# Band mask of a windowed attention: mask matmuls replaced by eight contraction rows and 32x32 triangles

## Chip, cores and metric

The kernel runs on one core of one Trainium2 chip. The metric is the time of one execution in microseconds (us) of device time; less is better. Three runs of the kernel before gave a median of 1679.41 us.

## The reference, cut to what matters

Two layers, each an attention-like block and a feed-forward block, over 4 sequences of 1024 tokens with 128 channels. The change is in the first layer's attention: 16 heads of 8 channels, and each token attends to tokens at a distance of at most 64.

```python
def _L0_attn_ref(x, Wqkv, bqkv, Wout, bout):
    H, WS = (16, 128)
    DH = D // H
    HALF = WS // 2
    ...
    scores = jnp.einsum('bhid,bhjd->bhij', q, k) * scale
    idx = jnp.arange(n)
    band = jnp.abs(idx[:, None] - idx[None, :]) <= HALF
    scores = jnp.where(band[None, None], scores, neg)
    attn = jax.nn.softmax(scores, axis=-1)
    out = jnp.einsum('bhij,bhjd->bhid', attn, v)
    ...
x = x + _L0_attn_ref(xn, ...) + _L0_ffn_ref(xn, ...)
xn = _layernorm(x, axis=-1)
x = x + _L1_attn_ref(xn, ...) + _L1_ffn_ref(xn, ...)
```

The other blocks (a mixture of eight experts, a state-space scan, a feed-forward with quantised operands) are untouched.

## The kernel before

Every engine has its own hand-written instruction stream, and semaphores order them. The work on the four sequences is staged: after a setup (weights, masks, constants) come sections C (projections and convolutions), M (experts of one sequence, scan of the sequence before) and T, separated by barriers in which all five engines take part. `sections` at line 194 is the order: C M T for the first sequence, then C M T for each next one, with work of two sequences in a section. Parameter `b0` is the sequence whose first layer is computed, `b1` the one whose second layer is. There are four T sections with attention; in the first `b1` is None, in the other three the second layer's feed-forward of the sequence before is woven in.

In a T section the 16 heads are four sets of four heads (`s` = 0 to 3), and a set is eight tiles of 128 queries (`i`). A tile of scores is 128 queries by 256 keys for each of four heads, which fills two PSUM banks; tiles take banks 0 and 1 or 2 and 3 in turn.

- First pass, `scores_q` (line 964): queries on the partitions. For each head, one matmul makes the raw scores (line 971, contraction over 73 rows: nine products of bf16 pieces and one row for the padding) and one adds the band mask (line 972: the identity times `mask_q`, 128 rows by 256 columns). VectorE takes each row's maximum from PSUM (`maxima`, line 1369), and TensorE may write a bank pair again only when its maximum has been taken (semaphore `max_r`).
- The negated maxima are split into three bf16 pieces, turned by TensorE (`turn_max`), written to DRAM and read back into three rows of `qs` (SyncE, lines 356 and 359), so that they are part of the second contraction.
- Second pass, `scores_k` (line 1052): keys on the partitions. For each head one mask matmul (line 1057, 256 columns) and two score matmuls of 128 columns (line 1059, 76 rows). ScalarE exponentiates the tile from PSUM (`probs`, line 694). `values` (line 1062) then multiplies by the values: eight fp32 matmuls of 9 output rows, written to the partition groups 0, 32, 64 and 96 (line 1073; each is two instructions in the trace). TensorE's order is `scores_k(i + 1)`, then `values(i)`.
- The order of the passes is (lines 1092 to 1096): first passes of sets 0 and 1, second passes of sets 0 and 1, then the same for sets 2 and 3, then the output projection (line 1103).
- With `b1`, the first pass of set 0 also computes the gate matmuls of the second layer (lines 978, 984, 989, with VectorE's 1378 and 1382), and that of set 2 its down projection (lines 996, 1005, 1007).
- `qs` and `ks` hold two sets. SyncE loads sets 2 and 3 inside T (`stack`, line 286, 18 DMAs a set): set 2 when the last `values` of set 0 is done, set 3 when that of set 1 is done and set 2 has landed. The first pass of set 2 waits for its landing (line 1012).

In the setup GpSimd builds the masks and then fills `ks` with zeros and makes two constant rows (lines 428 to 434); SyncE, after the loads of the experts' weights, waits for them (`rowset`, line 269), copies them into `qs` and `ks` with ten DMAs (lines 273 to 276), waits for the landing and goes to the first barrier (line 190).

The contraction rows are numbered by four constants:

```python
R_VALID = 9 * DH
R_MAX = R_VALID + 1
K_QK = R_VALID + 1
K_ALL = R_MAX + 3
```

Of the kernel before, what the change touches and what calls it, by code (L numbers as in the profile page):

```python
# [8 lines left out]
BF16 = mybir.dt.bfloat16  # L9
I32 = mybir.dt.int32  # L10
U32 = mybir.dt.uint32
ALU = mybir.AluOpType
# [3 lines left out]
P = 128  # L16
B, N = 4, 1024
# [4 lines left out]
NPAD = N + 2 * BAND  # L22
SETS = 4
HPS = HEADS // SETS
# [4 lines left out]
NEG = -1.0e30  # L29

R_VALID = 9 * DH
R_MAX = R_VALID + 1
K_QK = R_VALID + 1
K_ALL = R_MAX + 3


def program(nc, x, Wqkv, bqkv, Wout, bout, wr, w1, w2, W_in, conv_k, conv_b, W_x, W_dt, b_dt, A_log, Dp, W_out,
# [7 lines left out]
    with ExitStack() as ctx:  # L45
        def sb(name, shape, dt=F32, where=ctx):
            return where.enter_context(nc.sbuf_tensor(name, shape, dt))
# [19 lines left out]
        identb = sb("identb", [P, P], BF16)  # L67
# [81 lines left out]
        with ExitStack() as sec:  # L149
            st1 = [sb(f"st1_{i}", [P, 6, P], F32, sec) for i in range(STAGES)]  # L150
            st2 = [sb(f"st2_{i}", [P, F], F32, sec) for i in range(STAGES)]
            stg_s = sb("stg_s", [P, 6, P], F32, sec)
            std_s = sb("std_s", [P, F], F32, sec)
            wr_s = sb("wr_s", [3 * EXPERTS, P], F32, sec)
            tw = sb("tw", [P, 6 * P], F32, sec)
            am_w = sb("am_w", [P, 48], F32, sec)
            ri_w = sb("ri_w", [P, 48], F32, sec)
            al_s = sb("al_s", [P, 2, NST], F32, sec)
            win_x = sb("win_x", [P, DI], F32, sec)
            conv_s = sb("conv_s", [P, TAPS, DI], F32, sec)  # L160
            wdt_in = sb("wdt_in", [P, 2, DTR], F32, sec)
            wdt_s = sb("wdt_s", [DTR, DI], F32, sec)
            winT = sb("winT", [P, 2, P], F32, sec)
            wdtT = sb("wdtT", [DTR, 2, P], F32, sec)
            rows = sb("rows", [1, NPAD], BF16, sec)
            ones_row = sb("ones_row", [1, NPAD], BF16, sec)

        ps = ctx.enter_context(nc.psum_tensor("ps", [P, 8, 512], F32))

# [87 lines left out]
        def _(sp):  # L257
# [8 lines left out]
                sp.dma_start(d[0:96, 5, :], w1[e, F + 256:2 * F, :]).then_inc(S["st_in"][e % STAGES], 16)  # L266
                sp.dma_start(st2[e % STAGES][:, :], w2[e]).then_inc(S["st_in"][e % STAGES], 16)

            sp.wait_ge(S["rowset"], 3)
            sp.wait_ge(S["pad"], 2)  # L270
            for s in range(2):
                k3 = ks[s]
# [1 line left out]
                sp.dma_start(k3[R_VALID:R_VALID + 1, :, :], rows[0:1, :].unsqueeze(1).broadcast_to([1, HPS, NPAD])).then_inc(S["rowdma"], 16)  # L274
                for j in range(3):
                    sp.dma_start(k3[R_MAX + j:R_MAX + j + 1, :, :], ones_row[0:1, :].unsqueeze(1).broadcast_to([1, HPS, NPAD])).then_inc(S["rowdma"], 16)
            sp.wait_ge(S["rowdma"], 16 * 5 * 2)

            def stack(a, s):

# [102 lines left out]
        def _(pool):  # L383
# [48 lines left out]
            pool.wait_ge(S["rowset"], 2)  # L432
            pool.memset(rows[:, 0:BAND], NEG)
            pool.memset(rows[:, BAND + N:NPAD], NEG).then_inc(S["rowset"], 1)

            for name, k in CREDIT.items():
                pool.sem_inc(S[name], k)
# [306 lines left out]
        def _(pe):  # L744
# [143 lines left out]
            def M(b0, b1):  # L888
# [71 lines left out]
                for s in range(4):  # L960
                    down(2 * EXPERTS - 1, s)

            def T(b0, b1, ahead):
                def scores_q(s, i):

                    if b0 is None:
                        return
                    pe.wait_ge(S["max_r"], nth("max_r", (b0 * SETS + s) * TILES + i - 2))
                    for h in range(HPS):
                        o = bank(2 * (i % 2) + h // 2)[:, (h % 2) * 256:(h % 2) * 256 + 256]  # L970
                        pe.matmul(o, qs[s % 2][0:K_QK, h, i * P:(i + 1) * P], ks[s % 2][0:K_QK, h, i * P:(i + 2) * P], start=True, stop=False)  # L971
                        t = pe.matmul(o, identb[:, :], mask_q[:, :], start=False, stop=True)  # L972
                    t.then_inc(S["s1_p"], 1)

                def gate_turn(i):
                    f = b1 * TILES + i
# [69 lines left out]
                def second_pass(s):  # L1046

                    if b0 is None:
                        return
                    base = (b0 * SETS + s) * TILES  # L1050

                    def scores_k(i):
                        pe.wait_ge(S["p_r"], nth("p_r", base + i - 2))
                        for h in range(HPS):
                            o = bank(2 * (i % 2) + h // 2)[:, (h % 2) * 256:(h % 2) * 256 + 256]
                            q = qs[s % 2][0:K_ALL, h, i * P:(i + 1) * P]
                            pe.matmul(o, identb[:, :], mask_k[:, :], start=True, stop=False)  # L1057
                            for j in range(2):
                                t = pe.matmul(o[:, j * P:(j + 1) * P], ks[s % 2][0:K_ALL, h, (i + j) * P:(i + j + 1) * P], q, start=False, stop=(j == 1))  # L1059
                        t.then_inc(S["s2_p"], 1)  # L1060

                    def values(i):

                        o = bank(4 + i // 4)
                        if i % 4 == 0:
                            if s % 2 == 0:
                                pe.wait_ge(S["nmT_r"], nth("nmT_r", b0 * SETS + s + 1))
                            pe.wait_ge(S["o_c"], nth("o_c", (b0 * SETS + s) * 2 + i // 4 - 2))
                            pe.matmul(o, identb[:, :], zerob[:, :].unsqueeze(1).broadcast_to([P, 4, P]), start=True, stop=True, skip_group_check=True)
                        pe.wait_ge(S["p_r"], nth("p_r", base + i))  # L1070
                        for j in range(2):
                            for h in range(HPS):
                                t = pe.matmul(o[32 * h:32 * h + DH + 1, (i % 4) * P:(i % 4 + 1) * P], vaug[:, i + j, s * HPS + h, :],  # L1073
                                              pt[i % 2][:, h, j, :], start=False, stop=(j == 1), skip_group_check=True)
                        t.then_inc(S["pv_p"], 1)

                    pe.wait_ge(S["mp_in"], (b0 * SETS + s + 1) * 16)
                    pe.wait_ge(S["max_r"], nth("max_r", (b0 * SETS + s // 2 * 2 + 1) * TILES + TILES - 1))
                    if b1 is not None and s == 0:
                        pe.wait_ge(S["hb_r"], nth("hb_r", b1 * TILES + TILES - 1))  # L1080
                    if b1 is not None and s == 2:
                        pe.wait_ge(S["hqT_r"], nth("hqT_r", b1 * TILES + TILES - 1))
                        pe.wait_ge(S["res_r"], nth("res_r", b1 * TILES + TILES - 1))
                    scores_k(0)
                    for i in range(TILES):
                        if i + 1 < TILES:
                            scores_k(i + 1)
                        if i == 0 and s % 2 == 0:
                            turn_max(s + 1)
                        values(i)  # L1090
# [377 lines left out]

SIGNALS = (
    "std0_r", "std1_r", "xn0_r", "xn1_r", "link0", "link1", "dBu0_r", "dBu1_r", "ln0", "ln1", "q_scale",  # L1470
    "q_round", "den_r", "g_p", "a_p", "cc_p", "settled", "section", "h_s", "st_tr", "rowset",
    "pad", "rowdma", "stack_in", "x_in", "hi_r", "mid_r", "lo_r", "b_out", "part_out", "nmT_r", "mp_out", "mp_in", "pv_p",
    "res_r", "o_out", "cst", "x1_r", "hc_r", "yy_r", "y_r", "q_over", "q_done", "w_in", "a_neg",
    "st_cp", "wg_t", "wg_c", "xnT1_p", "xnT1_r", "xnT_p", "xnT_r", "conv_p", "u_r", "qk_p",
# [25 lines left out]
```

## Time and profile before

| | us |
|---|---|
| median of three runs | 1679.41 (1673.42 to 1681.12) |
| profiled execution, its own time | 1671.59 |
| span of the profiled execution | 1669.7 |
| TensorE busy | 1335.8 (80% of the span) |
| VectorE busy | 1199.0 (72%) |
| ScalarE busy | 749.9 (45%) |
| GpSimd busy | 638.1 (38%) |

The profiled execution is one run under the profiler; its own time is 1.9 us longer than its span. Busy times of TensorE come from modelled ends: matmuls overlap, so that the distance from one start to the next, not the duration of one, tells what a matmul takes of the engine. A share of busy time over the whole span says little about one stage; the four T sections lie at about 210 to 323, 557 to 688, 927 to 1059 and 1292 to 1424 us of the span.

### The profile page before, as it was taken

The page shows a single profiled execution, that of the slowest core. Times are in us where ns is not written, and L with a number is a line of the kernel's source. Part 1 is how long each engine was busy: PE and PEld are TensorE (multiplying, and loading weights), DVE is VectorE, ACT ScalarE, POOL GpSimd, SP SyncE. Part 2 cuts the span into 40 slices and gives each one's busy share as a digit, 9 for nine tenths or more (in the row PEclk, how much of TensorE's full clock was granted, in tenths as well). Part 3 has the DMA queues.
Part 4 walks back from the last instruction along what each step waited for, and adds up shares of the span by engine and source line. Part 5 has one row for each costly group of instructions (what it writes and reads, how often), then busy time and mean ns, then how long its engine had stood idle before and what let it go on. Part 6 is the DMA issues. An engine that isn't in the chain of part 4 may idle for free.

```text
span 1669.7 us, 26485 instructions
## 1 busy us (share of the span) xinstructions
PE 1335.8 (80%) x8790; PEld 826.5 (50%) x8790; DVE 1199.0 (72%) x2253; ACT 749.9 (45%) x1033; POOL 638.1 (38%) x524
## 2 busy tenths in 40 slices
PE   4599987988878888988877788979887888845564
PEld 3256655733444667634444567625444676412224
DVE  2334366458999875559999775659999874479974
ACT  3222132467657143566655143466654334243321
POOL 4000000007989140018988040029887130056523
PEclk9699999999999999999999899989999999979996
DMA  6120002014111021023110030022110030022200
GB/s 157 58 50 1 1 24 52 2 39 127 57 45 32 15 48 28 10 78 98 52 45 20 17 54 23 20 99 71 53 45 14 4 58 16 1 76 65 62 0 13
DMA packets 54753, 72.27 MB, mean 43 GB/s; under 512 B 8292, under 2 KB 25596, under 8 KB 54564
## 3 DMA queue, kind: packets, MB, share of 16 engines
q1 hardware_dynamic: 49456, 68.40, 15.5%
q10 hardware_dynamic: 5156, 2.12, 0.5%
q8 instruction: 73, 1.20, 0.3%
q14 instruction: 68, 0.56, 0.1%
HBM read 61.36 MB, written 9.04 MB: 42 GB/s over the span
## 4 chain that ended last, share of the span: by engine, by line
PE 50%; DVE 24%; issue 10%; ACT 8%; DMA 4%; SPq 2%; POOL 1%; ACTq 1%; DVEq 1%; POOLq 0%
PE ps L900 11%; DVE hs L1304 9%; PE ps L913 6%; PE ps L794 3%; DVE hc L1316 3%; DVE negmax L1369 3%; PE ps L1057 3%; PE ps L1073 3%; DMA ks<-parts_d 3%; PE ps L1059 3%; PE ps L971 3%; PE ps L972 2%; PE ps L1103 2%; DVE x L1290 2%; PE ps L802 2%
## 5 line engine op out<-in xcount | busy, mean ns | idle before, releaser
L468 POOL TENSOR_TENSOR dBu<-du,bs 128x512 f32<-128x512 f32 x256 | 324.9, 1274 | 256.1 <-DMA bs<-b_d 212.9
L900 PE MATMUL ps<-xnT,w1T 128*128 128x512 f32 (+1 forms) x768 | 384.9, 620 | 33.9 <-ACT sa L660 14.5
L1304 DVE TENSOR_TENSOR_SCAN hs<-ps,carry,dBu 128x512 f32<-128x512 f32 x256 | 319.7, 1265 | 23.3 <-ACT ps L668 12.0
L668 ACT ACTIVATE ps<-delta,A_s 128x512 f32<-128x512 f32 x256 | 173.3, 688 | 212.0 <-DVE hs L1304 211.4
L913 PEld LDWEIGHTS ps<-w2T,hT 128*128 128x128 f32 (+1 forms) x1536 | 195.9, 199 | 120.5 <-issue 69.0
L913 PE MATMUL ps<-w2T,hT 128*128 128x128 f32 (+1 forms) x1536 | 204.7, 285 | 46.4 <-DVE x L1290 46.4
L458 POOL TENSOR_TENSOR y<-y,hc 128x512 f32<-128x512 f32 x168 | 212.9, 1268 | 26.0 <-DVE hc L1316 26.0
L900 PEld LDWEIGHTS ps<-xnT,w1T 128*128 128x128 f32 (+1 forms) x768 | 130.9, 188 | 151.7 <-issue 114.2
L441 POOL COPY x<-x 128x1024 f32<-128x1024 f32 x4 | 4.1, 1037 | 492.5 <-DVEq L190 492.5
L1279 DVE TENSOR_TENSOR hT<-sa,ps 128x512 f32<-128x512 f32 (+1 forms) x192 | 129.3, 673 | 78.4 <-PE ps L900 56.7
L1369 DVE TENSOR_REDUCE negmax<-ps 128x4 f32<-128x1024 f32 x128 | 153.7, 1222 | 39.4 <-PE ps L972 38.3
L694 ACT ACTIVATE pt<-ps 128x1024 f32<-128x1024 f32 x128 | 130.0, 1022 | 114.8 <-PE ps L1059 114.8
L1316 DVE TENSOR_TENSOR hc<-hs,ps 128x512 f32<-128x512 f32 x256 | 171.0, 668 | 2.9 <-PE ps L935 0.7
L660 ACT ACTIVATE sa<-ps 128x512 f32<-128x512 f32 (+1 forms) x192 | 109.1, 594 | 133.0 <-PE ps L900 132.5
L971 PE MATMUL ps<-ks,qs 73*128 73x256 bf16 x512 | 125.6, 282 | 20.4 <-DVE negmax L1369 13.9
L1057 PE MATMUL ps<-mask_k,identb 128*128 128x256 bf16 x512 | 124.5, 279 | 10.7 <-issue 5.5
L925 PE MATMUL ps<-bcp,sel 96*128 96x512 bf16 x128 | 51.1, 399 | 95.7 <-DVE hc L1316 90.6
L972 PE MATMUL ps<-mask_q,identb 128*128 128x256 bf16 x512 | 125.1, 281 | 0.2 <-issue 0.2
L1059 PE MATMUL ps<-qs,ks 76*128 76x128 bf16 x1024 | 124.0, 221 | 0.0
L1421 DVE STREAM_TRANSPOSE turned<-att 128x512 f32<-128x512 f32 x32 | 22.8, 711 | 124.7 <-ACT att L718 115.1
L1059 PEld LDWEIGHTS ps<-qs,ks 76*128 76x128 bf16 x1024 | 101.8, 99 | 7.8
L925 PEld LDWEIGHTS ps<-bcp,sel 96*128 96x128 bf16 x128 | 12.5, 98 | 186.9 <-DVE hc L1316 178.7
(228 smaller groups left out, 1933.9 us busy)
## 6 DMA issues: line engine op xcount, KB each, us to landing
bs<-b_d SPq DMA_DIRECT2D x128, 256.0 KB, 3.3
qs<-parts_d SPq DMA_DIRECT2D x144, 64.0 KB
ks<-parts_d SPq DMA_DIRECT2D x144, 64.0 KB
parts_d<-part SPq DMA_DIRECT2D x8, 768.0 KB, 3.6
st<-in_L_ffn_w SPq DMA_DIRECT2D x16, 128.0 KB, 5.6
x_in<-in_L_attn_x SPq DMA_DIRECT2D x4, 512.0 KB, 4.2
out<-res SPq DMA_DIRECT2D x4, 512.0 KB, 3.2
st<-in_L_ffn_w SPq DMA_DIRECT2D x8, 176.0 KB, 5.9
```

Of the source, the lines that this page charges most:

```text
L458: pool.tensor_tensor(y[g][:, :], hc[g][0][:, :] if n_ == 1 else y[g][:, :], hc[g][n_ % 2][:, :], ALU.add)\
L468: pool.tensor_tensor(dBu[g][n_ % 2][:, :], du[:, g, tb * HALF:(tb + 1) * HALF], bs[n_ % RING][:, :], ALU.mult)\
L668: act.activation(decay_bank(g), delta[:, g, tb * HALF:(tb + 1) * HALF], ACT.Exp, scale=A_s[:, g, n_:n_ + 1]).then_inc(S["dA_r"], 1)
L900: pe.matmul(bank((2, 6)[k % 2] if gate else k % 2)[0:m, :], w1T[:, k // 3, gate * F + f0:gate * F + f0 + m], xnT[:, BAND + tb * HALF:BAND ...
L913: t = pe.matmul(bank(3)[:, s * P:(s + 1) * P], hT[e % 2][0:m, c, s * P:(s + 1) * P], w2T[0:m, e, c, :], start=(c == 0), stop=(c == 2))
L971: pe.matmul(o, qs[s % 2][0:K_QK, h, i * P:(i + 1) * P], ks[s % 2][0:K_QK, h, i * P:(i + 2) * P], start=True, stop=False)
L972: t = pe.matmul(o, identb[:, :], mask_q[:, :], start=False, stop=True)
L1057: pe.matmul(o, identb[:, :], mask_k[:, :], start=True, stop=False)
L1059: t = pe.matmul(o[:, j * P:(j + 1) * P], ks[s % 2][0:K_ALL, h, (i + j) * P:(i + j + 1) * P], q, start=False, stop=(j == 1))
L1304: dve.tensor_tensor_scan(hs[g][:, :], decay_bank(g), dBu[g][n_ % 2][:, :], carry[:, g, n_:n_ + 1], ALU.mult, ALU.add).then_inc(S["h_s"], 1)
L1316: dve.tensor_tensor(hc[g][n_ % 2][:, :], hs[g][:, :], bank(4), ALU.mult).then_inc(S["hc_r"], 1)
L1369: dve.tensor_reduce(negmax[:, i, :], bank(2 * (i % 2), 2).rearrange("p (h k) -> p h k", h=HPS), AX.X, ALU.max, negate=True).then_inc(S["ma ...
```

## The change

The mask is taken apart in blocks of 32 queries by 32 keys. Blocks that lie wholly outside the band are masked inside the score contraction: eight more rows (`R_BAND`), in which `band_k` marks the key's 32-block (modulo eight) and `band_q` holds -1e30 where a query's block and that key block are too far apart. The blocks that the band's edges cut are those on the diagonals of the two 128x128 halves of a tile; only for them a triangle is added, by `triangles`: eight matmuls for a tile, each with a 32x32 piece of the identity in row group and column group `b`, and 128 moving columns (two heads, two halves, 32 columns). The four mask matmuls of 256 columns in either pass go. The contraction grows from 73 to 81 rows in the first pass and from 76 to 84 in the second. In the setup GpSimd makes the three band tensors after the rows, and SyncE copies them with four more DMAs.

```diff
-R_MAX = R_VALID + 1
-K_QK = R_VALID + 1
+R_BAND = R_VALID + 1
+R_MAX = R_BAND + 8
+K_QK = R_MAX
 K_ALL = R_MAX + 3
+SUB = 32
...
-            sp.wait_ge(S["rowset"], 3)
+            sp.wait_ge(S["rowset"], 6)
...
+                sp.dma_start(qs[s][R_BAND:R_BAND + 8, :, :], band_q[:, :].unsqueeze(1).broadcast_to([8, HPS, N])).then_inc(S["rowdma"], 16)
+                sp.dma_start(k3[R_BAND:R_BAND + 8, :, :], band_k[:, 0:NPAD].unsqueeze(1).broadcast_to([8, HPS, NPAD])).then_inc(S["rowdma"], 16)
-            sp.wait_ge(S["rowdma"], 16 * 5 * 2)
+            sp.wait_ge(S["rowdma"], 16 * 7 * 2)
...
+            pool.memset(band_k[:, :], 0.0).then_inc(S["band"], 1)
+            pool.memset(band_q[:, :], NEG).then_inc(S["band"], 1)
+            pool.memset(band_t[:, :], NEG).then_inc(S["band"], 1)
+            pool.wait_ge(S["band"], 3)
+            pool.affine_select(out=by_sub(band_k), in_=by_sub(band_k), compare_op=ALU.not_equal, fill=1.0, base=0,
+                               pattern=[[0, 5], [1, 8], [0, SUB]], channel_multiplier=-1).then_inc(S["rowset"], 1)
...
+            pool.tensor_tensor(band_q[:, :], band_q[:, :], band_t[:, :], ALU.add).then_inc(S["rowset"], 2)
...
+            def triangles(mask, i):
+
+                for k in range(2):
+                    for b in range(0, P, SUB):
+                        o = bank(2 * (i % 2) + k)[b:b + SUB, :].rearrange("p (h j c) -> p h j c", h=2, j=2)[:, :, :, b:b + SUB]
+                        m = mask[b:b + SUB, :].rearrange("p (j c) -> p j c", j=2)[:, :, b:b + SUB].unsqueeze(1).broadcast_to([SUB, 2, 2, SUB])
+                        t = pe.matmul(o, identb[b:b + SUB, b:b + SUB], m, start=False, stop=True, skip_group_check=True)
+                return t
...
-                        pe.matmul(o, qs[s % 2][0:K_QK, h, i * P:(i + 1) * P], ks[s % 2][0:K_QK, h, i * P:(i + 2) * P], start=True, stop=False)
-                        t = pe.matmul(o, identb[:, :], mask_q[:, :], start=False, stop=True)
-                    t.then_inc(S["s1_p"], 1)
+                        pe.matmul(o, qs[s % 2][0:K_QK, h, i * P:(i + 1) * P], ks[s % 2][0:K_QK, h, i * P:(i + 2) * P], start=(h % 2 == 0), stop=True,
+                                  skip_group_check=True)
+                    triangles(mask_q, i).then_inc(S["s1_p"], 1)
...
-                            pe.matmul(o, identb[:, :], mask_k[:, :], start=True, stop=False)
                             for j in range(2):
-                                t = pe.matmul(o[:, j * P:(j + 1) * P], ks[s % 2][0:K_ALL, h, (i + j) * P:(i + j + 1) * P], q, start=False, stop=(j == 1))
-                        t.then_inc(S["s2_p"], 1)
+                                pe.matmul(o[:, j * P:(j + 1) * P], ks[s % 2][0:K_ALL, h, (i + j) * P:(i + j + 1) * P], q, start=(h % 2 + j == 0), stop=True,
+                                          skip_group_check=True)
+                        triangles(mask_k, i).then_inc(S["s2_p"], 1)
```

On TensorE, one tile of the second pass (`scores_k`, then `values` of the tile before) stands in the kernel before as follows; L1057 is the mask, L1059 the scores, L1073 the values.

```order
L1057 MATMUL ps<-mask_k,identb 128x256
L1059 MATMUL ps<-qs,ks 128x128 x2
L1057 MATMUL ps<-mask_k,identb 128x256
L1059 MATMUL ps<-qs,ks 128x128 x2
L1057 MATMUL ps<-mask_k,identb 128x256
L1059 MATMUL ps<-qs,ks 128x128 x2
L1057 MATMUL ps<-mask_k,identb 128x256
L1059 MATMUL ps<-qs,ks 128x128 x2
L1073 MATMUL ps<-pt,vaug 9x128 x8
```

Two such tiles in the changed kernel, where L1093 is the scores, L995 the triangles and L1108 the values:

```order
L1093 MATMUL ps<-qs,ks 128x128 x8
L995 MATMUL ps<-mask_k,identb 32x4x32 x8
L1108 MATMUL ps<-pt,vaug 9x128 x8
L1093 MATMUL ps<-qs,ks 128x128 x8
L995 MATMUL ps<-mask_k,identb 32x4x32 x8
L1108 MATMUL ps<-pt,vaug 9x128 x8
```

The eight score matmuls of a tile now follow each other directly, and the eight small matmuls stand between them and the values. A tile of the first pass likewise goes from four pairs of L971 and L972 to four score matmuls (L1006) and eight triangles.

On GpSimd, in the setup, these rows come in after the constant rows (L441 is the last of those) and before GpSimd's first work of a section (L467):

```order
L441 MEMSET rows 1x64
L446 MEMSET band_k 8x1280
L447 MEMSET band_q 8x1024
L448 MEMSET band_t 8x1024
L450 AFFINE_SELECT band_k<-band_k 8x1280
L452 AFFINE_SELECT band_q<-band_q 8x1024
L454 AFFINE_SELECT band_t<-band_t 8x1024
L457 AFFINE_SELECT band_q<-band_q 8x1024
L460 TENSOR_TENSOR band_q<-band_q,band_t 8x1024
L467 COPY x<-x 128x1024
```

SyncE's ten copies of rows, and four more, now stand behind all of these.

## Rows read from the trace of the kernel before

**Rows 1.** Timeline, second pass: start us, length us, engine, instruction, count [idle before].
```profile
592.45 0.28 PE L1057 MATMUL ps<-mask_k,identb 128*128 128x256 bf16 x1
...
593.25 0.28 PE L1059 MATMUL ps<-qs,ks 76*128 76x128 bf16 x2
...
593.46 0.63 PE L1073 MATMUL ps<-pt,vaug 128*9 128x128 f32 x16
...
593.56 1.02 ACT L694 ACTIVATE pt<-ps 128x1024 f32<-128x1024 f32 x1 [0.54 <-PE ps L1059]
...
594.01 0.28 PE L1057 MATMUL ps<-mask_k,identb 128*128 128x256 bf16 x1
```

**Rows 2.** Windows of L1073 alone: length; PE busy (count running), weight loads; clock; DMA.
```profile
593.40:593.56 0.16, 0.10 (x4) 0.11 (x8) 1.00 0.00 0
593.56:593.67 0.11, 0.11 (x8) 0.11 (x7) 1.00 0.00 0
```

**Rows 3.** Timeline, TensorE: values, then full-size fp32 matmuls.
```profile
680.24 0.62 PE L1073 MATMUL ps<-pt,vaug 128*9 128x128 f32 x16 [0.56 <-ACT pt L694]
680.80 1.38 PE L1103 MATMUL ps<-wout_s,att 128*128 128x128 f32 x10
```

**Rows 4.** Timeline, VectorE: first pass without other work (set 2, first T section).
```profile
263.38 9.50 DVE L1369 TENSOR_REDUCE negmax<-ps 128x4 f32<-128x1024 f32 x8
```

**Rows 5.** Timeline, first passes with second-layer work: set 0 (VectorE), then set 2 (TensorE).
```profile
558.06 1.22 DVE L1369 TENSOR_REDUCE negmax<-ps 128x4 f32<-128x1024 f32 x1 [1.72 <-PE ps L972]
...
560.25 1.23 DVE L1369 TENSOR_REDUCE negmax<-ps 128x4 f32<-128x1024 f32 x1
...
625.47 0.27 PE L971 MATMUL ps<-ks,qs 73*128 73x256 bf16 x1
...
626.36 0.61 PE L1005 MATMUL ps<-wo_s,u 128*128 128x128 f32 x4
...
627.81 0.27 PE L971 MATMUL ps<-ks,qs 73*128 73x256 bf16 x1
```

**Rows 6.** Timeline, second T section: last values of set 1, loads of sets 2 and 3, next pass.
```profile
601.85 3.03 SPq L286 DMA_DIRECT2D qs<-parts_d  x9
...
614.60 0.62 PE L1073 MATMUL ps<-pt,vaug 128*9 128x128 f32 x16 [0.56 <-ACT pt L694]
...
617.81 3.02 SPq L286 DMA_DIRECT2D qs<-parts_d  x9
...
617.91 0.90 PE L996 MATMUL ps<-ident,hb 128*128 128x128 f32 x3 [2.69 <-DMA ks<-parts_d]
```

**Rows 7.** Timeline, setup: GpSimd and SyncE's queue.
```profile
4.72 0.40 POOL L407 TENSOR_SCALAR_AFFINE_SELECT mask_q<-mask_q 128x256 bf16<-128x256 bf16 x1
...
5.63 0.29 POOL L411 TENSOR_SCALAR_AFFINE_SELECT mask_k<-mask_k 128x128 bf16<-128x128 bf16 x1
...
19.31 1.05 POOL L431 MEMSET ones_row<- 1x1152 bf16 x1
...
20.50 0.14 POOL L434 MEMSET rows<- 1x64 bf16 x1
...
21.82 0.76 SPq L273 DMA_DIRECT2D qs<-ones_row  x1
...
26.30 1.79 SPq L276 DMA_DIRECT2D ks<-ones_row  x3
```

**Rows 8.** Page, part 5: a GpSimd product of two tensors.
```profile
L468 POOL TENSOR_TENSOR dBu<-du,bs 128x512 f32<-128x512 f32 x256 | 324.9, 1274 | 256.1 <-DMA bs<-b_d 212.9
```

**Rows 9.** Waits of SyncE, 0 to 60 us: total us, times, longest.
```profile
SPq L186 <- ACTq L190: 10.5, 1, 10.5
```

**Rows 10.** Windows: PE busy (count), weight loads, DVE, ACT, POOL; granted clock; DMA.
```profile
1490.00:1550.00 60.00, 31.63 (x75) 11.63 (x75) 58.93 (x92) 20.06 (x29) 36.77 (x29) 1.00 0.26 66
577.00:586.00 9.00, 6.69 (x56) 4.68 (x56) 8.61 (x8) 1.00 (x1) 0.00 (x0) 1.00 0.03 9
616.40:623.20 6.80, 5.29 (x25) 4.72 (x26) 6.49 (x9) 0.53 (x2) 4.17 (x3) 0.50 0.37 68
```

More of the change, by code:

```diff
@@ L166, in program @@
             ones_row = sb("ones_row", [1, NPAD], BF16, sec)
+            band_q = sb("band_q", [8, N], BF16, sec)
+            band_t = sb("band_t", [8, N], BF16, sec)
+            band_k = sb("band_k", [8, N + 2 * P], BF16, sec)
         ps = ctx.enter_context(nc.psum_tensor("ps", [P, 8, 512], F32))
@@ L434, in _, with by_sub @@
             pool.memset(rows[:, BAND + N:NPAD], NEG).then_inc(S["rowset"], 1)
+            def by_sub(v):
+                return v[:, :].rearrange("r (a c w) -> r a c w", c=8, w=SUB)
+            pool.memset(band_k[:, :], 0.0).then_inc(S["band"], 1)
[4 more added lines that the diff above has]
+                               pattern=[[0, 5], [1, 8], [0, SUB]], channel_multiplier=-1).then_inc(S["rowset"], 1)
+            pool.affine_select(out=by_sub(band_q), in_=by_sub(band_q), compare_op=ALU.is_ge, fill=0.0, base=-1,
+                               pattern=[[0, 4], [1, 8], [0, SUB]], channel_multiplier=-1).then_inc(S["band"], 1)
+            pool.affine_select(out=by_sub(band_t), in_=by_sub(band_t), compare_op=ALU.is_ge, fill=0.0, base=-5,
+                               pattern=[[0, 4], [-1, 8], [0, SUB]], channel_multiplier=1).then_inc(S["band"], 1)
+            pool.wait_ge(S["band"], 5)
+            pool.affine_select(out=by_sub(band_q), in_=by_sub(band_q), compare_op=ALU.is_ge, fill=0.0, base=3,
+                               pattern=[[0, 4], [-1, 8], [0, SUB]], channel_multiplier=1).then_inc(S["band"], 1)
+            pool.wait_ge(S["band"], 6)
+            pool.tensor_tensor(band_q[:, :], band_q[:, :], band_t[:, :], ALU.add).then_inc(S["rowset"], 2)
             for name, k in CREDIT.items():
@@ L1470 @@
     "std0_r", "std1_r", "xn0_r", "xn1_r", "link0", "link1", "dBu0_r", "dBu1_r", "ln0", "ln1", "q_scale",
-    "q_round", "den_r", "g_p", "a_p", "cc_p", "settled", "section", "h_s", "st_tr", "rowset",
+    "q_round", "band", "den_r", "g_p", "a_p", "cc_p", "settled", "section", "h_s", "st_tr", "rowset",
     "pad", "rowdma", "stack_in", "x_in", "hi_r", "mid_r", "lo_r", "b_out", "part_out", "nmT_r", "mp_out", "mp_in", "pv_p",
```

## The prediction

> **What bounds the kernel now.** The attention lies in four T sections of some 115 to 130 us; I read a timeline of one second pass and of each kind of first pass, then the loads between the passes, then the setup.
>
> In the second pass TensorE sets the pace [rows 1]. A tile starts at 592.45 with its first mask and the next one at 594.01: 1.56 us. ScalarE exponentiates for 1.02 and was idle for 0.54 before, waiting for scores. The reader should take the tile apart by starts. A bf16 matmul of 256 columns takes 0.11 (eight from 625.47 to 626.36, [rows 5]). From 592.45 to 593.25 are four masks and three pairs of scores: 0.80 - 0.44 = 0.36, so a pair is 0.12 and one matmul of 128 columns 0.06. The last pair should free the engine at 593.37, but the values start at 593.46: 0.09 goes where full-width matmuls give way to those of 9 output rows. From there to the next tile are 0.55. So 0.92 + 0.09 + 0.55 = 1.56.
>
> In a first pass without second-layer work VectorE sets the pace: eight maxima run without a break in 9.50, 1.19 a tile [rows 4], where TensorE needs 0.89. There are ten such passes (four in the first T section, two in each of the others). In the first pass of set 0 with the gates, VectorE again has no free time in a cycle of 2.19 (558.06 to 560.25), and TensorE is close behind; in that of set 2 with the down projection TensorE is full: 2.34 (625.47 to 627.81) [rows 5].
>
> Between the second pass of set 1 and the first of set 2 stands a load. SyncE issues it at 601.85, when the values of set 0 are done; TensorE has its last values of set 1 at 614.60 and goes on only at 617.91, after 2.69 idle, released by that load [rows 6]. So the second pass of set 1 is covered already.
>
> **The change, part by part.** *Second pass.* Per tile four masks of 0.11 go and eight triangles come. The eight score matmuls cost 8 x 0.06 = 0.48. Then the array goes over to 32x32 pieces: 0.09, taken from the change of shape above, the nearest row. The price of a triangle is not in the trace. The nearest are the values: in the first 0.16 four are running, and in the next 0.11 four more start [rows 2], while a full-size fp32 matmul with as many columns takes (1.38 - 0.28) / 9 = 0.12 alone [rows 3]. Four column groups thus run in the time of one. A triangle streams 128 bf16 columns, 0.06 alone; eight in four groups are two rounds, 0.12, and 0.02 for starts that are not quite together (an estimate from the same windows): 0.14. Bounds: 0.06 if all overlap, 8 x 0.15 = 1.20 if each pays 0.06 and a change of shape of 0.09. I take 0.14, being nearest to rows of this shape. Then 0.09 to the values, and 0.55. Sum 0.48 + 0.09 + 0.14 + 0.09 + 0.55 = 1.35, a gain of 0.21 a tile.
>
> ScalarE keeps up: its exponential starts 0.19 after the scores end (593.37 to 593.56) and takes 1.02, and the values that need it come one cycle and 0.09 later, 1.44.
>
> A pass of eight tiles gains 1.7. Sets 0 and 2 pass it on: set 0 moves the load, set 2 what follows. Set 3 I count with seven tiles, 1.5 (an estimate: its first exponentials queue behind ScalarE's copy for the set before). Set 1 gives nothing, as its end waits for the load. So 1.7 + 1.7 + 1.5 = 4.9 in a T section, 19.6 in four. Late next is the load of set 2: TensorE waits about 1.5 longer for it than now.
>
> *First pass.* A tile's TensorE time goes from 0.89 to 4 x 0.11 + 0.09 + 0.14 + 0.09 = 0.76. In the ten plain passes VectorE's 1.19 hides that; if this cover went, each tile would be worth 0.13. With second-layer work an fp32 matmul follows, whose weights can no longer be loaded ahead; at most one turn of 0.12. That leaves 0.01 to 0.13 a tile, in set 2 alone (VectorE holds set 0): 24 tiles, 0.2 to 3.1. I take 0, since the exposed load is likely.
>
> *Eight more rows.* A matmul's time goes with its columns, which stay; the scores of 73 and of 128 rows alternate at 0.11 each [rows 5]. Nothing.
>
> *Setup.* GpSimd ends its rows at 20.64. It adds three fills at 1.05 per 1152 columns (3.0), four selects at 0.29 for 128 and 0.40 for 256 columns, thus 1.06 for 1024 and 1.28 for 1280 (4.5) [rows 7], a sum of 1024 columns at 1.27 per 512 (2.5, [rows 8]), and some 0.5 between: 10.5. SyncE's copies then start at 31.1 and not at 21.82, and four more at 0.6 (1.79 for three, [rows 7]) are 2.4: 11.7 later. SyncE waits 10.5 for ScalarE at the first barrier now [rows 9], so 1.2 comes out; all engines wait for that barrier. Bounds 0 (the sum in bf16 may be half as long) and 3.
>
> *Clock.* After the wait for the load the granted clock is 0.50 (1.2 GHz) from 616.40 to 623.20 [rows 10]. A longer wait may make the stretch longer: half as long again in four sections, at half speed, is 4 x 1.7 = 6.8; the other bound is 0. I take 2.
>
> *Sum:* -19.6 + 0 + 1.2 + 2 = -16.4. The profiled execution took 1671.59, so 1655.2; the median of the runs shown is 7.8 above it, so **1663**. By the bounds the mechanism alone spans about 1648 to 1670.
>
> **The rivals.**
>
> *Triangles one after another (slower).* The mechanism is in `triangles`: four row groups write one PSUM bank. If they do not overlap, or the placing in groups does not take effect (the change then does not do what it says), eight cost 0.48 and not 0.14. The second pass then takes 1.69 against 1.56: 0.13 x 96 visible tiles = 12.5. First passes with second-layer work take 0.44 + 0.09 + 0.48 + 0.09 = 1.10, up to 1.22, against 0.89: 48 tiles, 10 to 16. With the setup 24 to 30: about 1706. The sign turns where a triangle's turn passes some 0.035. For it: rows 2 show overlap only of column groups that use all 128 rows. Against: each triangle also has a column group of its own, so no two write the same partitions. The Trainium skill, "TensorEngine Tiling (Array Packing)", section Restrictions and Gotchas, states that different row tiles cannot access the same PSUM bank at the same time; by that the time would be this rival's 1706, by the rows 1663. No row here shows it.
>
> *Each triangle also pays a change of shape.* 1.20 a tile for 0.14: 0.85 x 96 = 82, set 1 beyond its cover 16, 48 x 0.93 = 45, plain passes at 1.73 against 1.19, 80 x 0.54 = 43: near 1865. Against: the values pay the 0.09 once for sixteen [rows 1, 2].
>
> *The gain of set 0 is lost too.* If the load lands no earlier, for its own traffic or because something else comes last at that point, only sets 2 and 3 count: 4 x 3.2 = 12.8, less 3.2: 1670. For it: the load takes 16 us from 601.85 to 617.81, far longer than its issue [rows 6].
>
> *The clock falls in plain first passes.* TensorE would stream 0.58 of 1.19 there. At 1.2 GHz a tile takes 2 x 0.58 + 0.18 = 1.34, 0.15 over VectorE's pace, x 80 = 12: 1675. Against: it is busy for 6.69 of 9 us in such a pass and for 31.63 of 60 in a late stretch, both at clock 1.00 [rows 10].
>
> **How the numbers follow.** Forecast 0.62; triangles in turn 0.14; change of shape each 0.04; set 0 lost 0.10; clock 0.10. The range 1648 to 1686 takes in all but the two slow cases, 0.82. A measurement of this kernel tells about 0.5% from no change, 8.4 us: 1671 to 1688. Faster 0.68: the forecast but for its upper edge, and most of the lost-set case; same 0.14: the clock case and those edges; slower 0.18.
>
> **What would show it.** Right: tiles of the second pass 1.35 apart; triangles in two rounds of four; plain first passes still 1.19 a tile with VectorE unbroken; over 4 us idle before the first pass of set 2; SyncE last at the first barrier, by about 1. Wrong: triangles 0.06 apart or more, second-pass tiles at 1.6 or above, or plain first passes slower than 1.19.

## The result, and the profile after

The changed kernel takes 1691.5 us (median of 20 runs, 1681.5 to 1712.6) beside 1673.5 us of the kernel before (20 runs, 1655.5 to 1689.4): a ratio of 1.0122, 95% interval 1.0098 to 1.0147. It is **1.2% slower**; forecast was 1663 with a range of 1648 to 1686, and 1663 is 1.0% below the 1679.4 known then. The profiled execution of the change has a span of 1685.8 us, 16.1 more than the one before.

The first thing that differs is part 2 of the page, the granted clock of TensorE in 40 slices (tenths of full speed, 2.4 GHz; 9 is 90% or more). Before:

```profile
PEclk9699999999999999999999899989999999979996
```

and after, where the new dips lie in the T sections, but for those of the setup at the start:

```profile
PEclk8689967899999887999999788999999697979996
```

Windows over the four T sections, from the first maximum to the first matmul with `Wout`. The columns are length; busy time (count) of TensorE, weight loads, VectorE, ScalarE, GpSimd; granted clock; DMA. Before:

```profile
211.21:315.71 104.50, 87.64 (x1184) 62.83 (x1182) 59.45 (x92) 41.27 (x44) 0.00 (x0) 0.98 0.15 31
558.06:680.80 122.74, 109.55 (x1328) 83.77 (x1326) 85.77 (x140) 49.05 (x74) 17.77 (x12) 0.96 0.16 31
928.88:1051.58 122.70, 108.68 (x1327) 82.80 (x1326) 85.99 (x140) 49.05 (x74) 17.78 (x12) 0.97 0.15 27
1293.70:1416.94 123.24, 109.68 (x1327) 83.50 (x1326) 83.74 (x124) 49.06 (x74) 18.83 (x12) 0.96 0.13 27
```

After:

```profile
220.83:329.44 108.61, 94.99 (x1436) 52.44 (x1434) 60.34 (x92) 41.29 (x44) 0.00 (x0) 0.70 0.14 30
572.14:695.27 123.13, 108.03 (x1580) 69.11 (x1580) 85.71 (x140) 49.08 (x74) 17.80 (x12) 0.86 0.15 31
938.45:1062.01 123.56, 110.31 (x1580) 70.06 (x1580) 85.93 (x140) 49.07 (x74) 17.81 (x12) 0.84 0.15 29
1302.02:1434.60 132.58, 118.85 (x1580) 73.68 (x1580) 83.15 (x124) 49.07 (x74) 18.34 (x12) 0.77 0.12 25
```

The sections should have become 4.9 us shorter each. They became 4.1, 0.4, 0.9 and 9.3 longer, 14.7 in all, at a clock of 0.70 to 0.86 in place of 0.96 to 0.98. The rest of the 16.1: the first maximum comes 9.6 later (220.83 for 211.21, the setup), and the stages between the sections and behind the last are 8.2 shorter. That last part has no explanation here: the change does not touch those stages, and over the twelve profiles of this case they sum to anything from 977 to 989.

**Where the clock is full, the change does what was forecast.** Timeline of TensorE in the second pass of set 1, second section, answering to [rows 1]:

```profile
626.06 0.62 PE L1093 MATMUL ps<-qs,ks 84*128 84x128 bf16 x8
626.61 0.29 PE L995 MATMUL ps<-mask_k,identb 32*32 32x128 bf16 x8
626.83 0.62 PE L1108 MATMUL ps<-pt,vaug 128*9 128x128 f32 x16
627.39 0.62 PE L1093 MATMUL ps<-qs,ks 84*128 84x128 bf16 x8
627.94 0.29 PE L995 MATMUL ps<-mask_k,identb 32*32 32x128 bf16 x8
```

From 626.06 to 627.39 is 1.33 (forecast 1.35): scores 0.55, triangles 0.22, values 0.56. Windows over the triangles alone show their two rounds; in brackets is the count running:

```profile
627.93:627.96 0.03, 0.02 (x4) 0.02 (x6) 1.00 0.28 68
627.96:628.00 0.04, 0.04 (x4) 0.04 (x8) 1.00 0.59 154
628.00:628.03 0.03, 0.03 (x8) 0.03 (x8) 1.00 0.00 0
```

Four run within the first 0.03 us, no more join until 628.00, then four more.

**But TensorE is often at half clock (1.2 GHz), and there a tile costs 2.27.** The timeline of the second pass of set 0, fourth section, TensorE and ScalarE among other lines:

```profile
1339.53 1.03 PE L1093 MATMUL ps<-qs,ks 84*128 84x128 bf16 x8
...
1340.49 0.40 PE L995 MATMUL ps<-mask_k,identb 32*32 32x128 bf16 x8
...
1340.82 1.04 PE L1108 MATMUL ps<-pt,vaug 128*9 128x128 f32 x16
...
1341.79 1.03 PE L1093 MATMUL ps<-qs,ks 84*128 84x128 bf16 x8
...
1343.21 1.02 ACT L720 ACTIVATE pt<-ps 128x1024 f32<-128x1024 f32 x1 [1.24 <-PE ps L995]
```

Windows of the same kernel (columns as above): two plain first passes at half clock, most of one at full clock, the second pass of set 0 in the fourth section with what lies ahead of it, and the two tiles above:

```profile
276.40:301.00 24.60, 20.10 (x187) 8.93 (x187) 20.40 (x23) 1.00 (x1) 0.00 (x0) 0.50 0.23 46
...
654.76:660.80 6.04, 4.38 (x68) 2.39 (x67) 6.04 (x7) 1.00 (x1) 0.00 (x0) 1.00 0.03 8
...
1323.00:1353.70 30.70, 28.14 (x330) 15.30 (x330) 20.32 (x30) 10.42 (x11) 5.54 (x4) 0.50 0.02 5
...
1339.53:1344.06 4.53, 4.53 (x68) 2.68 (x65) 1.87 (x4) 1.87 (x2) 2.77 (x2) 0.50 0.01 5
```

From 1323.0 to 1353.7 the mean clock is 0.50, so it never rises, although TensorE is busy for 28 of 30.7 us. In a plain first pass at half clock VectorE no longer runs unbroken, as it did in [rows 4]; it waits for the triangles between pairs of maxima:

```profile
276.36 2.35 DVE L1404 TENSOR_REDUCE negmax<-ps 128x4 f32<-128x1024 f32 x2
279.05 2.52 DVE L1404 TENSOR_REDUCE negmax<-ps 128x4 f32<-128x1024 f32 x2 [0.34 <-PE ps L995]
281.75 2.52 DVE L1404 TENSOR_REDUCE negmax<-ps 128x4 f32<-128x1024 f32 x2 [0.18 <-PE ps L995]
```

2.70 for two tiles is 1.35 a tile, the 1.34 that the clock rival had.

Added up by kind of pass over the four sections (first passes from the first to the last maximum, second passes from the first to the last exponential, from the timelines; gated passes are those with second-layer work, plain ones those without; sets 0 and 2 are even, 1 and 3 odd), with the kernels of the experiments beside them:

| profiled execution | first maximum at | plain first passes (10) | gated first passes (6) | second passes, even sets (8) | second passes, odd sets (8) | mean clock |
|---|---|---|---|---|---|---|
| before | 211.2 | 98.6 | 104.6 | 110.4 | 94.3 | 0.937 |
| after | 220.8 | 104.2 | 102.8 | **132.1** | 84.1 | 0.886 |
| masks_back | 220.8 | 99.6 | 103.4 | 112.0 | 94.3 | 0.932 |
| first_only | 221.8 | 102.2 | 100.3 | 125.2 | 94.3 | 0.898 |
| second_only | 220.2 | 98.9 | 104.0 | 123.6 | 84.1 | 0.908 |
| filler | 220.5 | 105.7 | 103.2 | 103.2 | 84.1 | 0.932 |
| fix_setup | 212.7 | 105.3 | 102.6 | 131.6 | 84.1 | 0.886 |
| filler_fix | 211.3 | 104.3 | 105.0 | 101.5 | 84.1 | 0.937 |
| filler2_fix | 211.1 | 104.7 | 101.9 | 97.5 | 84.1 | 0.937 |
| masks_fill_fix | 210.8 | 99.6 | 99.6 | 108.8 | 94.3 | 0.936 |

The 14.7 us come out of this: +21.7 in the even second passes, -10.2 in the odd ones, +5.6 in plain first passes, -1.8 in gated ones, and -0.6 between passes. The odd second passes gain 1.3 each, a little less than the 1.5 that 0.21 makes over seven distances of tiles. The even ones, which start behind a first pass and the waits for its maxima, lose 2.7 each. The granted clock over the eight even second passes, taken one by one, is 0.94 to 1.00 before and 0.50 to 0.76 after; over the odd ones it is 1.00 in both.

**The setup.** VectorE quantises the small weights while GpSimd makes the band tensors. VectorE (some lines of the timeline):

```profile
22.63 1.05 DVE L239 TENSOR_SCALAR am_w<-am_w 128x48 f32<-128x48 f32 x1
...
24.20 1.92 DVE L255 TENSOR_TENSOR stg_s<-stg_s,ri_w 128x768 f32<-128x768 f32 x1
26.15 1.52 DVE L245 TENSOR_SCALAR tw<-stg_s 128x768 int32<-128x768 int32 x1
...
31.16 2.75 DVE L257 TENSOR_TENSOR stg_s<-stg_s,tw 128x768 f32<-128x768 f32 x1
33.95 0.96 DVE L258 TENSOR_TENSOR stg_s<-stg_s,am_w 128x768 f32<-128x768 f32 x1
```

GpSimd in the same stretch:

```profile
22.70 0.94 POOL L448 MEMSET band_t<- 8x1024 bf16 x1
23.78 1.54 POOL L450 TENSOR_SCALAR_AFFINE_SELECT band_k<-band_k 8x1280 bf16<-8x1280 bf16 x1
25.28 1.97 POOL L452 TENSOR_SCALAR_AFFINE_SELECT band_q<-band_q 8x1024 bf16<-8x1024 bf16 x1
...
30.48 2.62 POOL L460 TENSOR_TENSOR band_q<-band_q,band_t 8x1024 bf16<-8x1024 bf16 x1 [0.15 <-POOL band_q L457]
```

TensorE's first transposes of these weights:

```profile
39.05 1.43 PE L784 MATMUL ps<-ident,stg_s 128*128 128x128 f32 x6 [8.41 <-DVE std_s L258]
```

SyncE's waits, 0 to 70 us (total, times, longest), answering to [rows 9]:

```profile
SPq L278 <- POOL band_q L460: 12.0, 1, 12.0
SPq L195 <- DMA ks<-band_k: 3.3, 1, 3.3
SPq L191 <- ACTq L195: 3.0, 1, 3.0
```

Four of the six stretched VectorE lines end at 23.68, 26.12, 27.67 and 33.91, each 0.04 to 0.81 behind the end of a GpSimd operation (23.64, 25.32, 27.25, 33.10), and L258, with GpSimd done, takes its usual 0.96. The quantisation ends at 38.99 and not at 33.08, the transposes wait 8.41 for it, and SyncE's load of `x` behind the barrier goes out at 49.44 and not at 40.73. SyncE waits 3.0 for ScalarE there, so it is not the last. Of the 8.7 us from 40.73 to 49.44 the quantisation makes 5.9. The other 2.8 are TensorE's and ScalarE's work between it and the load, 10.45 us long at a granted clock of 0.65, where it was 7.65 at 1.00 before.

### The profile page after: what moved, and what is told of

It is laid out like the page before. It is cut to its first block, busy times and chain, and to the rows that moved or that the text cites. A ratio compares the mean times of both kernels' runs of the same rounds, so it can differ in the third digit from the quotient of the medians.

```text
span 1685.8 us, 28548 instructions
## 1 busy us (share of the span) xinstructions
PE 1347.1 (80%) x9814; PEld 773.0 (46%) x9814; DVE 1205.7 (72%) x2253; ACT 749.8 (44%) x1033; POOL 649.9 (39%) x532
## 3 DMA queue, kind: packets, MB, share of 16 engines
q8 instruction: 81, 1.33, 0.4%
## 4 chain that ended last, share of the span: by engine, by line
PE 49%; DVE 24%; issue 10%; ACT 9%; DMA 3%; POOL 2%; SPq 1%; ACTq 1%; DVEq 1%; POOLq 0%
PE ps L926 11%; DVE hs L1339 9%; PE ps L939 5%; PE ps L1093 4%; PE ps L1108 4%; PE ps L820 3%; DVE negmax L1404 3%; DVE hc L1351 3%; PE ps L1006 3%; PE ps L995 3%; DMA ks<-parts_d 2%; PE ps L1138 2%; PE ps L828 2%; DVE x L1325 2%; ACT L694 1%
## 5 line engine op out<-in xcount | busy, mean ns | idle before, releaser
L467 POOL COPY x<-x 128x1024 f32<-128x1024 f32 x4 | 4.2, 1038 | 495.2 <-DVEq L195 495.2
L1006 PE MATMUL ps<-ks,qs 81*128 81x256 bf16 x512 | 97.7, 325 | 21.2 <-DVE negmax L1404 15.0
L1093 PE MATMUL ps<-qs,ks 84*128 84x128 bf16 x1024 | 96.0, 249 | 10.9 <-issue 5.5
L1108 PE MATMUL ps<-pt,vaug 128*9 128x128 f32 x2048 | 93.1, 307 | 8.6 <-ACT pt L720 8.3
L1093 PEld LDWEIGHTS ps<-qs,ks 84*128 84x128 bf16 x1024 | 70.5, 111 | 43.7 <-issue 35.7
L526 POOL TENSOR_TENSOR hb<-hb,rinv 128x704 f32<-128x704 f32 x16 | 22.5, 1407 | 159.7 <-DVE rinv L240 159.7
```

## Experiments

Theory: the shorter matmul work lets the granted clock fall. First rival: the small matmuls cost their time themselves. Second rival: the setup and the eight extra rows make the loss.

**1. masks_back: the four full-width masks again in both passes; band rows, setup and DMAs stay.**

```diff
-                        pe.matmul(o, qs[s % 2][0:K_QK, h, i * P:(i + 1) * P], ks[s % 2][0:K_QK, h, i * P:(i + 2) * P], start=(h % 2 == 0), stop=True,
-                                  skip_group_check=True)
-                    triangles(mask_q, i).then_inc(S["s1_p"], 1)
+                        pe.matmul(o, qs[s % 2][0:K_QK, h, i * P:(i + 1) * P], ks[s % 2][0:K_QK, h, i * P:(i + 2) * P], start=True, stop=False)
+                        t = pe.matmul(o, identb[:, :], mask_q[:, :], start=False, stop=True)
+                    t.then_inc(S["s1_p"], 1)
...
-                        triangles(mask_k, i).then_inc(S["s2_p"], 1)
+                            pe.matmul(o, identb[:, :], mask_k[:, :], start=True, stop=False)
```

> The changed kernel with the four mask matmuls back in both passes and no triangles; the eight band rows, their making in the setup and their four DMAs stay. Theory S (the setup loses time because GpSimd makes the band tensors beside VectorE's quantisation of the weights): the T sections take what they took before (104.5 us from the first maximum to the output projection in the first, 122.7 in the others), VectorE's quantisation from 21.6 us lasts some 17.5 us and not 11, and the whole is 8 to 10 us slower than before. Rival (the time was lost elsewhere in the setup, or the added rows cost TensorE something): the setup is late by 1 to 2 us only, or the scores of 81 and 84 rows stand more than 0.112 and 0.06 us apart.

Measured 1676.7 us, ratio 1.0031 (0.9992 to 1.0071), clock 0.932. Tiles are as long as before (94.3 in the odd second passes), so 81 and 84 rows cost nothing; the setup's 9.6 us are all there. The triangles thus make some 0.9 of the 1.2% (1.0122 against 1.0031, two sets of runs), and the second rival falls as the main cause. The clock over the even second passes is 0.90 to 1.00 again.

**2. first_only: triangles in the first pass, masks in the second** (the second half of the diff above alone).

> Triangles in the first pass, masks in the second. Theory C (the granted clock falls in the plain first passes because TensorE has less to do there): plain first passes at 1.30 to 1.40 us a tile with clock 0.5 in several of them, second passes at 1.56 once the clock is back, which happens within a few tiles; 5 to 10 us slower than masks_back. Rival (only the thin second pass loses the clock): plain first passes at 1.19 with clock 1.0 and no difference from masks_back.

Measured 1698.5 us (four runs), 1.0172 (1.0135 to 1.0209), clock 0.898: no faster than with both (the intervals overlap), and 22 us over masks_back where I had expected 5 to 10. VectorE's eight maxima of one plain first pass here, where masks_back has 9.50 without a break:

```profile
278.30 10.45 DVE L1404 TENSOR_REDUCE negmax<-ps 128x4 f32<-128x1024 f32 x8
```

The plain first passes give only 2.6 us of it (102.2 against 99.6 in the table); the even second passes, whose instructions are those of before, give 13.2. The low clock is carried into the pass behind: over these eight passes it is 0.72 to 0.95.

**3. second_only: masks in the first pass, triangles in the second** (the first half).

> Masks in the first pass, triangles in the second. Theory C: the clock stays up in the first passes and is still up when a second pass begins; tiles of the second pass 1.33 us apart from the third or fourth on in every set, gain 15 to 19 us against masks_back, so 6 to 10 us faster than before. Rival (the second pass with triangles loses the clock by itself): tiles at 2.27 us for half a pass or more, and no gain against masks_back.

Measured 1681.4 us (four runs), 1.0114 (1.0050 to 1.0179), clock 0.908: the gain over masks_back that I expected did not come. The first passes are nearly all at full clock again (98.9 in the plain ones), and the clock falls in the second pass itself, at its start. Timeline of TensorE, second section, set 0:

```profile
595.63 0.62 PE L1093 MATMUL ps<-qs,ks 84*128 84x128 bf16 x8 [1.32 <-DVE negmax L1404]
...
599.05 0.61 PE L1104 MATMUL ps<-zerob,identb 128*128 128x512 bf16 x1 [1.26 <-ACT nmT L714]
599.59 1.04 PE L1108 MATMUL ps<-pt,vaug 128*9 128x128 f32 x16
600.57 1.03 PE L1093 MATMUL ps<-qs,ks 84*128 84x128 bf16 x8
```

and its windows:

```profile
595.60:599.00 3.40, 2.16 (x40) 1.56 (x40) 3.06 (x9) 2.10 (x3) 0.89 (x1) 0.88 0.00 0
599.05:605.08 6.03, 6.03 (x82) 3.25 (x82) 4.64 (x8) 2.64 (x3) 4.28 (x4) 0.51 0.04 11
605.08:610.70 5.62, 5.62 (x133) 3.69 (x129) 1.68 (x4) 4.17 (x6) 0.32 (x1) 1.00 0.01 3
```

After a wait of 1.32 for the last maxima and 1.26 for ScalarE's copy of the turned maxima, TensorE runs at half clock for 6 us, always busy. The waits alone do not do it. The kernel of experiment 1 has the same two at the same place:

```profile
596.09 0.28 PE L1092 MATMUL ps<-mask_k,identb 128*128 128x256 bf16 x1 [1.32 <-DVE negmax L1404]
...
599.86 0.39 PE L1104 MATMUL ps<-zerob,identb 128*128 128x512 bf16 x1 [1.26 <-ACT nmT L714]
```

and its window over what follows shows the full clock:

```profile
598.00:612.00 14.00, 12.18 (x219) 8.83 (x218) 9.72 (x18) 9.13 (x11) 5.54 (x4) 1.00 0.02 6
```

With the masks the even passes sum to 112.0, with triangles to 123.6, while the odd ones, without such waits, gain 10.2.

**4. filler: the changed kernel with four spare matmuls of 256 columns in tiles 2 to 7 of the plain first passes**, behind the triangles' signal, into a bank that nobody reads.

```diff
                     triangles(mask_q, i).then_inc(S["s1_p"], 1)
+                    if i >= 2 and (b1 is None or s % 2):
+                        for h in range(HPS):
+                            pe.matmul(bank(6)[:, 0:256], identb[:, :], mask_q[:, :], start=True, stop=True)
```

> The changed kernel with four mask matmuls more, written to a spare PSUM bank that nobody reads, behind the triangles of tiles 2 to 7 of the plain first passes. TensorE works 0.44 us more in these tiles, which VectorE hides (1.19 a tile). Theory C: more work makes it faster: clock 1.0 in the plain first passes, second passes at 1.33 from the start, 12 to 20 us faster than the changed kernel. Rival (the time is lost to something other than the clock): the same as the changed kernel, or slower by up to 0.44 x 60 = 26 us.

Measured 1661.6 us, 0.9969 (0.9943 to 0.9995), clock 0.932. The same triangles and the same setup, with more work on TensorE: 1.5% less time than the change, some 26 us. The even second passes, which got no spare work, go from 132.1 to 103.2, at a clock of 0.87 to 1.00. The plain first passes, which got it, do not get shorter (105.7 for 104.2): what they give is the clock of the pass behind. This rules out the first rival: the small matmuls are cheap, and what they lost was the clock.

**5. fix_setup: the changed kernel with the fill of `ks` and the constant rows on VectorE**, so that GpSimd's band rows are done before VectorE quantises.

```diff
-                pool.memset(ks[s][:, :, :], 0.0).then_inc(S["pad"], 1)
+                dve.memset(ks[s][:, :, :], 0.0).then_inc(S["pad"], 1)
...
-            pool.memset(ones_row[:, :], 1.0).then_inc(S["rowset"], 1)
+            dve.memset(ones_row[:, :], 1.0).then_inc(S["rowset"], 1)
```

> The changed kernel with the zero fill of ks and the constant rows made by VectorE, which is idle then, so that GpSimd is through with the band tensors at about 23 us and hardly beside VectorE's quantisation. Theory S (VectorE's operations stretch while GpSimd works): the quantisation is back near 11 us, the first T section starts 7 to 9 us earlier than in the changed kernel, the whole is 7 to 9 us faster than the changed kernel, still slower than before by 8 to 12. Rival (the setup is late because SyncE's 14 copies are): the copies start earlier too, but VectorE's operations keep their stretched lengths.

Measured 1689.5 us, 1.0101 (1.0039 to 1.0164). The quantisation has its old times; two of its lines:

```profile
22.45 0.19 DVE L239 TENSOR_SCALAR am_w<-am_w 128x48 f32<-128x48 f32 x1
...
26.33 0.96 DVE L257 TENSOR_TENSOR stg_s<-stg_s,tw 128x768 f32<-128x768 f32 x1
```

The first maximum comes at 212.7, 8.1 earlier. At the end only 2 us of it are seen beside the change's median, which is inconclusive, so both were run again, together:

> The changed kernel once more, beside its version with the setup mended, so that the setup's share is read on one chip. Both theories: some 1.2% slower than the kernel before (1.010 to 1.015), about 1690 us.

> The changed kernel with the zero fill of ks and the constant rows on VectorE, so that GpSimd's band rows are done before VectorE quantises. Theory (GpSimd beside VectorE costs 9.6 us before the first layer, and this comes through to the end): 6 to 10 us below the changed kernel in the same set of runs, a ratio 0.004 to 0.006 lower. Rival (the time saved ahead is given back later, since the granted clock is 0.886 either way): within 3 us of it. The spans of the profiled executions so far (1685.8 and 1678.0) speak for the first, the medians (1691.5 and 1689.5, of different sets of runs) for the second.

1690.9 us (1.0085, 1.0047 to 1.0123) and 1684.9 us (1.0065, 1.0037 to 1.0092): 5.9 us by the medians, 0.002 by the ratios, whose intervals overlap. The stage itself does not always give the 8.1: in the profile of setup_again the first maximum comes at 216.9, 4.0 before that of after_again, where the weights had landed later (VectorE begins at 24.30, for 21.46 in fix_setup). In both runs with the edit alone TensorE's work behind the quantisation ran at a clock of 0.67, with the same setup in filler_fix (experiment 6) at 1.00; why is open. With the filler the same edit takes the ratio from 0.9969 to 0.9883 (experiments 4 and 6, two sets of runs), 14 us, more than the 9.2 by which the first maximum is earlier. That the edit gives VectorE its old times is shown; how much reaches the end is not settled.

**6. filler_fix: 4 and 5 together.**

> The kernel of the run filler (spare matmuls behind the triangles in plain first passes) with the setup of fix_setup. Both theories together: 7 to 9 us faster than the run filler, thus 0.7% to 1.1% faster than before. If setup and clock are not independent, the same as the run filler.

Measured 1654.2 us, 0.9883 (0.9835 to 0.9931), clock 0.937: 1.2% faster than the kernel before. Its row of clocks:

```profile
PEclk9699997998999998999999899999999999989997
```

**7. filler2_fix: spare matmuls also at three idle places of TensorE** (24 ahead of the wait for the load of set 2, 8 ahead of the wait for the maxima and 6 behind `turn_max` in the even second passes).

> filler_fix with spare matmuls also where TensorE stands idle: 24 ahead of the wait for the load of set 2, 8 ahead of the wait for the last maxima, 6 behind turn_max in the second pass of sets 0 and 2. Theory C: the half-speed stretches at the start of the second passes and of the first pass of set 2 go; 3 to 8 us faster than filler_fix. Rival: the spare matmuls stand in the way of what the waits release, the same or up to 5 us slower.

Measured 1653.2 us, 0.9880 (0.9832 to 0.9928). The even second passes come down to 97.5, 4.0 below filler_fix, and the four sections together take 9.1 less, yet its span is 2.8 longer (1652.1 against 1649.3), by stages that the edit does not touch. I had expected 3 to 8 us less; no difference at the end can be told.

**8. masks_fill_fix: masks in both passes, mended setup, and the spare matmuls of 7**, without those of 4.

> The masks in both passes, no triangles, with the setup of fix_setup and the spare matmuls of filler2_fix at the idle places. It tells how much of a gain is the clock's and how much the triangles'. Theory C: 2 to 6 us faster than before by the clock at the idle places, and 15 to 20 us slower than filler2_fix, since the second pass keeps 1.56 us a tile. Rival (the triangles are worth nothing, the spare matmuls all): the same time as filler2_fix.

Measured 1665.6 us, 0.9953 (0.9920 to 0.9987), clock 0.936. Against filler2_fix 0.0073 are left, 12 us (the intervals just overlap): that is what the triangles are worth when the clock is alike, the spare matmuls of 4 counted in. In the profiled executions the four sections are 17.8 shorter with the triangles (452.1 for 470.0). I had expected 15 to 20 at the end.

## Why the prediction was wrong

- **Cost of a tile: right at full clock.** 1.33 for 1.35; triangles in two rounds; the odd second passes 10.2 us shorter in sum. The two rivals that made the triangles dear fell. By the Trainium skill, "TensorEngine Tiling (Array Packing)", section Restrictions and Gotchas, row tiles cannot use one PSUM bank at the same time; here four in one bank run within 0.03 us, and the measurement decides.
- **Eight more rows, nothing: right** (masks_back).
- **Gated first passes, 0: right within the noise** (102.8 for 104.6).
- **Clock, "I take 2", bounds 0 to 6.8: the step that failed.** It priced a longer wait for a load and nothing else. In the rival "The clock falls in plain first passes" the tile was right (1.35 for 1.34), but it looked at that pass alone, at +12 with a chance of 0.10. That pass lost 5.6; the even second passes, for which I had counted a gain of 13.6 (eight at 1.7) and no loss of clock, lost 21.7. The evidence that I set against it [rows 10] was the wrong kind: that TensorE was busy for 6.69 of 9 us at clock 1.00 said nothing about the pass once its work was shorter. After the change it is busy for 20.10 of 24.60 at 0.50.
- **The longer wait for set 2: wrong.** TensorE should have idled over 4 us before it; in the four sections it idled 1.3, 1.5, 1.7 and 3.8. In the second section, where it idled 2.69 before, the second pass of set 1 did end 1.5 sooner behind the issue of the load (the issue is at 618.11), but from the issue to the next matmul there are 13.4 us and not 16.1. What made the load shorter is open. Before, the four waits were 0.9, 2.7, 3.3 and 3.3: the longer wait that the clock term had priced was not there (none is more than 0.5 longer, two are shorter). The 0.9, in the first section, was for ScalarE and not for the load; there the prediction's reading of the second section did not hold. The lines after, in the second section:

```profile
629.36 0.62 PE L1108 MATMUL ps<-pt,vaug 128*9 128x128 f32 x16 [0.57 <-ACT pt L720]
631.48 0.54 PE L1031 MATMUL ps<-ident,hb 128*128 128x128 f32 x3 [1.50 <-DMA ks<-parts_d]
```

- **Setup, "1.2 comes out": wrong, 9.6 up to the first maximum.** I counted GpSimd's operations and SyncE's queue behind them, and the size of the queue was about right (SyncE's first copy at 33.1, for 31.1). I did not look at what VectorE does in those 12 us. It is VectorE that was held up, by 5.9, and with it TensorE's transposes and the barrier; another 2.8 went to the lower clock behind it, and 0.9 came between the load of `x` and the first maximum. The bound of 3 missed all of that.

So the gain of the triangles was there, 17.8 us in the four sections for a forecast of 19.6, of which 12 us show at the end (masks_fill_fix against filler2_fix). It was to be had only with the clock held up; the setup was moved in both. The 20 us from the kernel before to filler_fix are not all theirs: with masks, the spare matmuls of 7 and the mended setup give 9 by the medians (1674.4 to 1665.6).

## What to carry to other kernels

Work taken from TensorE is not sure to be time gained: ask what the granted clock does in that stage, and in the one behind it, when TensorE has less to do, above all where short waits stand at the start of a pass. Try the shorter code with a few spare matmuls at the thin place before giving it up; here that turned 1.2% slower into 1.2% faster (with the setup mended). When work is added to GpSimd, look at what VectorE does in the same microseconds, not only at who waits for GpSimd.

## What the runs showed of the hardware

- TensorE stayed at 1.2 GHz for 30.7 us (1323.0 to 1353.7) while it was busy for 28.1 of them. The Trainium skill, "TensorE: Matmul & The Clock Gate", section "HAM oscillation — how this bites in real kernels", tells of clocks that fall at waits for data. The falls in second_only also lie behind waits, but behind the same waits of 1.32 and 1.26 us masks_back stays at 1.00, so a wait alone does not do it here. What in the shorter work lets the clock fall was not tried and stays open.
- GpSimd work on 8 partitions held up VectorE's on 128: 0.96 became 1.92 and 2.75, and 0.19 became 1.05. The Trainium skill, "SBUF — State Buffer", section "SBUF: two separate sides", states that the two engines share a pair of ports by a lock for a whole instruction; the ends of VectorE's operations just behind those of GpSimd's agree.
- Eight 32x32 matmuls of 128 columns in four row and column groups in two banks took 0.22 up to the start of the values at full clock, where four full-width ones of 256 columns took 0.44.
